# Split one-pass products and stacked remainders in the two nibble pipelines of a graph and FFN kernel

## The chip, the cores and the metric

The kernel runs on one core of one Trainium2 chip. The metric is the device time of one execution in microseconds (us). The engines are named as in the profile: PE is TensorE's matrix products, PEld its weight loads, DVE is VectorE, ACT is ScalarE, POOL is GpSimd, and SP is the engine that only issues DMAs. They run side by side and wait for each other by semaphores alone.

## What is computed

The reference adds four blocks to x, a matrix of 3125 nodes by 512 features, each on a layer norm of x: a graph attention (eight heads, softmax over the incoming edges), the nibble unit, a graph convolution of three layers, and a SwiGLU FFN with ternary weights. The change lies in the nibble unit:

```python
def _pipeline(h, W, b):                      # W: 3 x 160 x 160
    for i in range(3):
        h = jnp.einsum('bspd,od->bspo', h, W[i]) + b[i]
        if i < 2:
            h = jax.nn.relu(h)
    return h
...
y_add = _pipeline(x_ge, Wa, ba)
y_sub = _pipeline(x_ge, Ws, bs)
y = jnp.where(m_add[..., None, None], y_add, jnp.where(m_sub[..., None, None], y_sub, x_ge))
```

For each node, x_ge has two positions of 160 features, of which four can differ from zero (two decoded nibbles and two opcode values), and of the last layer only outputs 100 and 101 are used. So layer 1 is a contraction over five rows (four features and a one for the bias), layer 2 is 160 by 160, and layer 3 gives two numbers per position and pipeline. The result picks a one-hot that is added to x.

## The kernel before, in words

The 3125 nodes are 25 tiles (NT) of 125 nodes (T). The kernel is a sequence of stages, each a `with phase(nc)` block: place_edges, project, adjacency, attention, attention_out, nibble_pipelines, alu_out, gcn and swiglu. Within a stage each engine has a queue of its own, written out in the order in which it is to work; at the end of a stage all engines meet, and SP clears the semaphores of that stage one by one (L111), before the next one starts. So no work of one stage runs beside work of another.

attention_out (L1198) normalizes the attention's sums, applies Wff, adds the residual, and takes per tile what the nibble unit needs: nib (the decoded nibbles), marks and opc. SP loads one tile of x per turn there (L1241).

The weights of the nibble unit are loaded by SP at the end of its queue in place_edges (load_nibble_weights, L1388); PE waits for all of them (L300), turns W2 (L304), and DVE copies it from PSUM (L406). b2, the bias of layer 2, is loaded with one value per partition.

nibble_pipelines (L1404) works on groups of two tiles, which is 13 groups of 500 columns (2 tiles x 2 positions x 125 nodes), the last one of 250. DVE first builds feat (five values per node and position) from nib and opc. Then `over` runs a loop whose queue on each engine is a fixed order of steps, each for a group some turns older:

- DVE copies a group's features into fst (L1468).
- PE transposes them, four per group (L1531), then makes layer 1 for pipeline q = 0 (L1540), layer 2 for q = 0 of the group before (L1553), the same for q = 1, and layer 3 of the group before that (L1565). The 160 features are two parts of 128 and 32 (GE_PARTS), each with a contraction of 128 that is padded with zeros, so a group has 4 + 8 + 4 products, all in float32.
- ACT copies the transposed features from PSUM (L1487), rectifies layer 1 (L1494) and layer 2 with its bias (L1504), two instructions for each q, and copies layer 3 (L1513).

Layer 1 has a PSUM tile per q (ps1), layer 2 one for both (ps2). After the loop PE turns the results back in 50 small transposes (L1575), and DVE adds the last bias (L1477). In float32 each product shows in the trace as two records. In other stages the operands are split into a part rounded to fp32r (hi) and a remainder (lo), and product3 (L1683) sums lo x hi, hi x lo and hi x hi.

Of the kernel before, what the change touches and what calls it, by code (L numbers as in the profile page):

```python
# [26 lines left out]
P = 128  # L27
# [117 lines left out]
def build(nc, x, src, dst, Wk, bk, Wq, bq, Wv, bv, Wff, bff, Wa, ba, Ws, bs,  # L145
# [10 lines left out]
    with ExitStack() as whole:  # L156
# [29 lines left out]
        after_attention(nc, sb_in, ident, eps, x, Wff, bff, nibble_w, acc, rescale, q, dis, x2_d, g_d)  # L186
# [6 lines left out]
def place_edges(nc, sb_in, c, src, dst, key_d, nibble_w, Wa, ba, Ws, bs):  # L193
# [3 lines left out]
    with phase(nc) as sem, ExitStack() as ph:  # L197
# [41 lines left out]
        nibble_loads = 16 * 2 * (5 + 6 + 1)  # L239
# [944 lines left out]
def after_attention(nc, sb_in, ident, eps, x, Wff, bff, nibble_w, acc, rescale, x2, dis, x2_d, g_d):  # L1184
# [6 lines left out]
    attention_out(nc, sb_in, ident, eps, x, Wff, bff, acc, rescale, dis, x2, nib, marks, opc)  # L1191
    res = sb("res", [P, NT, 2, 2, 2])
    nibble_pipelines(nc, sb_in, ident, nibble_w, nib, opc, res)
    alu_out(nc, sb_in, eps, marks, res, acc, dis, x2, x2_d, g_d)
    feat_stack.close()


def attention_out(nc, sb_in, ident, eps, x, Wff, bff, acc, rescale, dis, x2, nib, marks, opc):  # L1198

    with phase(nc) as sem, ExitStack() as ph:  # L1200
# [34 lines left out]
        def _(sp):  # L1235
# [7 lines left out]
            over(sp, NT, (0, load))  # L1243

# [142 lines left out]

def load_nibble_weights(nc, sp, weights, w_in, Wa, ba, Ws, bs):  # L1388

    w1, w2n, w3, b2, b3 = (weights[k] for k in ("w1", "w2n", "w3", "b2", "b3"))  # L1390
    with nc.allow_non_contiguous_dma(reason="a few columns of small weights"):
        for q, (W, bias) in enumerate(((Wa, ba), (Ws, bs))):
# [3 lines left out]
            for n, o, m in GE_PARTS:  # L1396
                sp.dma_start(w2n[0:m, q, n, :], W[1, o:o + m, :]).then_inc(w_in, 16)
                sp.dma_start(w3[0:m, q, n, :], W[2, 100:102, o:o + m].rearrange("o d -> d o")).then_inc(w_in, 16)
                sp.dma_start(b2[0:m, q, n:n + 1], bias[1:2, o:o + m].rearrange("o d -> d o")).then_inc(w_in, 16)
            sp.dma_start(b3[:, q, :], bias[2:3, 100:102].to_broadcast([P, 2])).then_inc(w_in, 16)  # L1400
    return 2 * (5 + 6 + 1)


def nibble_pipelines(nc, sb_in, ident, weights, nib, opc, res):  # L1404
# [5 lines left out]
    NG = -(-NT // G)  # L1410

    def tiles_of(g):
        return NT - (NG - 1) * G if isinstance(g, int) and g == NG - 1 else G

    with phase(nc) as sem, ExitStack() as ph:
# [3 lines left out]
        feat = sb("feat", [P, NT + 1, 2, 5])  # L1419
        w1, w2, w3, b2, b3 = (weights[k] for k in ("w1", "w2", "w3", "b2", "b3"))  # L1420
        fst = sb("fst", [P, 2, G * 2, 5])
        fT = sb("fT", [P, 2, C])
        h1 = sb("h1", [P, 2, 2, 2, C])
        h2 = sb("h2", [P, 2, 2, 2, C])
        w1p = sb("w1p", [P, 2, GE])
        w3p = sb("w3p", [P, 2, 2, 4])
        r3T = sb("r3T", [4, NT * 2 * T])
# [4 lines left out]
        chain = sem("p5_chain")  # L1432
        padded, staged, f_psum, f_ready, w3_ready, l1, r1, l2, r2, l3, r3, r_psum = (
            sem("p5_" + n) for n in ("padded", "staged", "f_psum", "f_ready", "w3_ready", "l1", "r1", "l2", "r2", "l3", "r3",
                                     "r_psum"))
        block = ph.enter_context(nc.Block())

        @block.gpsimd
        def _(pool):
            nc.gpsimd.memset(w1p[:], 0.0).then_inc(padded, 1)  # L1440
            nc.gpsimd.memset(fT[:], 0.0).then_inc(padded, 1)
            pool.wait_ge(padded, 1)
            nc.gpsimd.tensor_copy(w1p[0:5], w1[0:5]).then_inc(padded, 1)
            nc.gpsimd.memset(h1[:, :, :, 1, :], 0.0).then_inc(padded, 1)
            nc.gpsimd.memset(h2[:, :, :, 1, :], 0.0).then_inc(padded, 1)

        @block.vector
        def _(dve):
            c = Chain(dve, chain)
            for first, end in ((GE - P, 64), (64, P)):  # L1450
                nc.vector.memset(w2[first:end, :, 1, :], 0.0)
            c.link(nc.vector.memset(w3p[:], 0.0))
            for q in range(2):
                for n, o, m in GE_PARTS:
                    t = nc.vector.tensor_copy(w3p[0:m, q, n, 2 * q:2 * q + 2], w3[0:m, q, n, :])
            t.then_inc(w3_ready, 1)
            c.link(nc.vector.memset(feat[:], 1.0))
            c.link(nc.vector.tensor_scalar(set_[0:T], nib[0:T], 0.0, None, ALU.is_gt))
            c.link(nc.vector.tensor_scalar(val[0:T], nib[0:T], -1.0, 16.0, ALU.mult, ALU.add))
            c.link(nc.vector.tensor_tensor(val[0:T], val[0:T], set_[0:T], ALU.mult))  # L1460
            for a in range(2):
                c.link(nc.vector.tensor_copy(feat[0:T, 0:NT, :, a], val[0:T, :, 2 * a:2 * a + 2]))
            for p in range(2):
                c.link(nc.vector.tensor_copy(feat[0:T, 0:NT, p, 2:4], opc[0:T]))
            def stage(g, s):
                dve.wait_ge(f_psum, g + 1)
                k = tiles_of(g)
                nc.vector.tensor_copy(fst[0:T, s, 0:k * 2, :].rearrange("p (t q) f -> p t (q f)", q=2),  # L1468
                                      feat[0:T, bass.ds(g * G, k), :, :].rearrange("p t q f -> p t (q f)")
                                      ).then_inc(staged, 1)  # L1470

            over(dve, NG, (0, stage), peel=1)
            dve.wait_ge(r_psum, 1)
            back = psF[0:T, 0:NT * 8].rearrange("p (t a q r) -> p t a q r", a=2, q=2, r=2)
            for q in range(2):
                for a in range(2):
                    nc.vector.tensor_tensor(res[0:T, :, q, a, :], back[:, :, a, q, :],  # L1477
                                            b3[0:T, q, :].rearrange("p (o r) -> p o r", o=1).to_broadcast([T, NT, 2]),
                                            ALU.add)

        @block.scalar
        def _(act):
            def features(g, s):
                act.wait_ge(f_psum, g + 3)
                act.wait_ge(l1, 2 * g + 2)
                cols = tiles_of(g) * 2 * T
                nc.scalar.copy(fT[0:5, s, 0:cols], psF[0:5, 0:cols]).then_inc(f_ready, 1)  # L1487

            def layer1(q):
                def rectify(g, s):  # L1490
                    act.wait_ge(l1, 2 * g + q + 5)
                    cols = tiles_of(g) * 2 * T
                    for n, o, m in GE_PARTS:
                        t = nc.scalar.activation(h1[0:m, s, q, n, 0:cols], ps1[0:m, q, n, 0:cols], ACT.Relu)  # L1494
                    t.then_inc(r1, 1)

                return rectify

            def layer2(q):
                def rectify(g, s):  # L1500
                    act.wait_ge(l2, 2 * g + q + 1)
                    cols = tiles_of(g) * 2 * T
                    for n, o, m in GE_PARTS:
                        t = nc.scalar.activation(h2[0:m, s, q, n, 0:cols], ps2[0:m, n, 0:cols], ACT.Relu,  # L1504
# [854 lines left out]
```

## Time and profile before

| | us |
|---|---|
| median of three runs | 4417.91 |
| the three runs | 4417.32 to 4423.23 |
| the profiled execution | 4423.33 |
| its span, from the first to the last instruction | 4421.6 |

| engine | busy us | share of the span |
|---|---|---|
| PE | 3629.2 | 82% |
| PEld | 2640.5 | 60% |
| DVE | 2547.8 | 58% |
| ACT | 1378.4 | 31% |
| POOL | 551.7 | 12% |

The mean granted clock of TensorE is 0.948 of full speed. A busy share is a mean over all stages; what binds one stage is read from that stretch alone. Matmuls are pipelined: the time from one start to the next says how fast they follow each other, while the duration of one record is longer.

### The profile page before, as it was taken

Reading aid. Unit: us, or ns where it says so; the run is one execution under the profiler, and the core shown is the slowest. Engines: PE = TensorE matmul, PEld = TensorE weight load, DVE = VectorE, ACT = ScalarE, POOL = GpSimd, SP = SyncE. Lnnn points to the kernel's source line nnn. Section 1 sums busy time; section 2 is a strip of 40 time slices with the busy share of each in tenths; the row PEclk is TensorE's granted clock in tenths of the full one; section 3 lists DMA queues with packets and bytes.
Section 4 is the critical chain, followed back from the end, with each engine's and each line's share of the span. In section 5 each row is a group of like instructions: output and inputs, shape, how many; then the busy total and the mean of one; then the engine's idle time right before and its main releaser. Section 6 shows DMA issues by size and latency. Waiting matters only on the chain. (4 is left out here: it accounts for less than half of the span.)

```text
span 4421.6 us, 62146 instructions
## 1 busy us (share of the span) xinstructions
PE 3629.2 (82%) x16639; PEld 2640.5 (60%) x16640; DVE 2547.8 (58%) x5654; ACT 1378.4 (31%) x4260; POOL 551.7 (12%) x543
## 2 busy tenths in 40 slices
PE   0178886776899999999569549989997998699999
PEld 0145554333555555555432238887896887698988
DVE  9777776887999999998760323342342321422221
ACT  0010000554778787878113211111111000321211
POOL 0000000001444444443330000000000000000000
PEclk9999998998999999999889769999998999799999
DMA  3120000224777777776100175575567543310100
GB/s 130 25 84 28 25 29 24 116 116 177 239 246 248 247 248 249 245 249 206 47 23 0 44 233 150 163 260 178 159 192 254 155 147 119 104 38 26 37 30 19
DMA packets 252779, 586.81 MB, mean 133 GB/s; under 512 B 24840, under 2 KB 120200, under 8 KB 251109
## 3 DMA queue, kind: packets, MB, share of 16 engines
q1 hardware_dynamic: 185829, 339.38, 23.7%
q0 software_dynamic: 66816, 245.68, 17.3%
q8 instruction: 80, 1.31, 0.1%
q14 instruction: 54, 0.44, 0.0%
HBM read 471.28 MB, written 113.69 MB: 132 GB/s over the span
## 5 line engine op out<-in xcount | busy, mean ns | idle before, releaser
L1854 PE MATMUL psA<-adj,x_hi 125*128 125x500 f32 (+1 forms) x2100 | 774.6, 369 | 134.4 <-DMA adj<-adj_d 133.9
L1854 PE MATMUL psA<-adj,x_lo 125*128 125x500 f32 (+1 forms) x2100 | 771.5, 367 | 0.0
L961 POOL DMA_INDIRECT t_kv<-kv_d,t_index x464 | 469.6, 1012 | 852.9 <-PE t_psA L1074 434.4
L1074 PE MATMUL t_psA<-t_kv,t_oh 128*125 128x261 f32 x1856 | 462.4, 391 | 64.5 <-DVE acc L1153 50.8
L1854 PEld LDWEIGHTS psA<-adj,x_hi 125*128 125x128 f32 x2100 | 398.2, 190 | 186.0 <-DMA adj<-adj_d 137.1
L1074 PEld LDWEIGHTS t_psA<-t_kv,t_oh 128*125 128x125 f32 x1856 | 332.2, 187 | 241.2 <-issue 94.5
L1002 ACT ACTIVATE t_kv<-t_kv 128x64 f32<-128x64 f32 x1856 | 466.8, 334 | 5.8 <-issue 5.8
L1057 PE MATMUL t_psQ<-q,t_ohT 125*128 x928 | 446.3, 603 | 0.3 <-issue 0.3
L1854 PEld LDWEIGHTS psA<-adj,x_lo 125*128 125x128 f32 x2100 | 398.4, 190 | 46.4
L1948 DVE TENSOR_TENSOR z_lo<-psA,z_hi 128x500 fp32r<-128x500 f32 (+1 forms) x84 | 46.5, 617 | 601.8 <-ACT z_hi L1902 601.8
L1100 DVE TENSOR_TENSOR t_kv<-t_psQ,t_kv 128x1024 f32<-128x1024 f32 x232 | 288.3, 1243 | 43.5 <-PE t_psQ L1057 42.5
L1902 ACT CAST z_hi<-psA 128x500 fp32r<-128x500 f32 (+1 forms) x84 | 38.6, 546 | 794.7 <-PE psA L1854 794.7
L1105 DVE TENSOR_REDUCE t_kv<-t_kv 128x16 f32<-128x1024 f32 x232 | 282.6, 1218 | 6.0
L790 PE MATMUL a_ps<-onehot 128*128 128x512 f16 x544 | 206.4, 418 | 89.5 <-DVE onehot L882 89.4
L880 DVE TENSOR_SCALAR onehot<-a_row,a_item_code 128x640 f16<-128x640 f16 x544 | 208.4, 383 | 41.9 <-PE a_ps L792 26.4
L1057 PEld LDWEIGHTS t_psQ<-q,t_ohT 125*128 125x128 f32 x928 | 158.7, 191 | 121.8 <-issue 116.8
L2216 DVE TENSOR_TENSOR hid<-sg,psU 128x376 f32<-128x376 f32 (+1 forms) x99 | 51.2, 518 | 268.5 <-ACT sg L2278 268.5
L503 DVE TENSOR_SCALAR p_hot<-chunk,chunk_of 128x464 f16<-128x464 f16 x416 | 140.6, 338 | 109.5 <-PE psS L586 107.7
L1685 PE MATMUL psM<-w_qkv_lo,yT_hi 128*125 128x512 f32 x300 | 139.9, 466 | 61.4 <-DVE q L537 61.4
L586 PE MATMUL psS<-p_hot 128*128 128x464 f16 x832 | 184.2, 366 | 0.0
L790 PEld LDWEIGHTS a_ps<-onehot 128*128 128x128 f16 x544 | 55.0, 101 | 179.7 <-issue 141.4
L2278 ACT ACTIVATE sg<-psG 128x376 f32<-128x376 f32 (+1 forms) x99 | 45.8, 462 | 364.7 <-PE psU L1687 364.6
(404 smaller groups left out, 6725.3 us busy)
## 6 DMA issues: line engine op xcount, KB each, us to landing
adj<-adj_d SPq DMA_DIRECT2D x300, 250.0 KB, 2.7
adj<-adj_d SPq DMA_DIRECT2D x225, 188.0 KB, 2.4
adj_d<-slab SPq DMA_DIRECT2D x4, 6250.0 KB
adj_d<-slab SPq DMA_DIRECT2D x3, 4700.0 KB
member<-key_d SPq DMA_DIRECT2D x8, 1664.0 KB, 19.6
hi_d<-st_hi SPq DMA_DIRECT2D x50, 256.0 KB, 2.0
lo_d<-st_lo SPq DMA_DIRECT2D x50, 256.0 KB, 2.3
x_hi<-hi_d SPq DMA_DIRECT2D x10, 1280.0 KB, 7.7
```

What stands on the lines that cost most here:

```text
L503: v.tensor_scalar(hot[:, r, 0:SC], chunk[:], chunk_of[:, k:k + 1], None, ALU.is_equal)
L586: t = nc.tensor.matmul(psS[:, a, 0:SC], hot[:, r, SC + a * P:SC + (a + 1) * P], hot[:, r, 0:SC], start=(k == 0), stop=(k == EC - 1))
L790: nc.tensor.matmul(ps[:, bass.ds(at, 512)], onehot[:, u % OR, WS:WS + P], onehot[:, u % OR, 0:512], start=False, stop=True, skip_group_che ...
L880: v.tensor_scalar(onehot[:, u % OR, 0:WS], row[:].rearrange("p q r -> p (q r)"), item_code[:, bass.ds(i + u, 1)], None, ALU.is_equal)
L961: nc.gpsimd.indirect_dma_start(kv[:, 2 * (u % U) + h, :], None, kv_d, bass.IndirectOffsetOnAxis(ap=index[:, u // MAC % 2, col:col + 1], ax ...
L1002: t = nc.scalar.mul(rows, rows, kv[:, k, D + 1 + h:D + 2 + h])
L1057: t = nc.tensor.matmul(psQ[:, u % 2, h, :], ohT[0:T, u % 2, h * P:(h + 1) * P], q[0:T, bass.ds(tile * D, D)], start=True, stop=True)
L1074: t = nc.tensor.matmul(psA[0:T, a, 0:AH], oh[:, u % U, h, :], kv[:, 2 * (u % U) + h, D + a * AH:D + (a + 1) * AH], start=(h == 0), stop=(h ...
L1100: v.tensor_tensor(rows, psQ[:, u % 2], rows, ALU.mult).then_inc(prod, 1)
L1105: v.tensor_reduce(kv[:, k:k + 2, D + 1:D + 1 + H], kv[:, k:k + 2, 0:D].rearrange("p c (h d) -> p c h d", h=H), AX.X, ALU.add).then_inc(red ...
L1685: nc.tensor.matmul(out, a[0], b[1], start=start, stop=False)
L1854: t = nc.tensor.matmul(psA[:, f, 0:w], xs[k][0:T, s, f * P:(f + 1) * P], ring[0:T, n % AR, 0:w], start=(s == 0 and k == 0), stop=(s == NT ...
```

## The change

The two pipelines work with fp32r operands. ACT writes the rectified result rounded to fp32r (h_hi), and DVE subtracts it from the rectified PSUM for the remainder (h_lo). The 32 features beyond 128 are computed three times by layer 1 and layer 2 (output parts of 128 and 96 columns), so that they stand in three groups of 32 partitions of one tile, h_st; in its middle group DVE puts their remainder. Against stacked weights (hi, hi, lo, and two rows for the bias of layer 2 with ones in h_st) one product of 98 rows gives all three terms for them and the bias. Layer 1 gets features stacked the same way, as hi, lo, hi (15 rows). So a layer-2 output part is four products, and layer 3 four for each q.

The stacked weights need copies of the weights on other partitions: at the end of SP's queue in attention_out 13 small DMAs make them, and SP waits for them. Masks by lane, the splitting of the weights and the stacking are done by ACT and DVE at the start of nibble_pipelines. The loops are written out in full instead of with `over`, with a semaphore per q and step. ps1 is now one tile for both q, ps2 one tile per q. fst, w1p, w3p, b2 and most of POOL's memsets go; r3T lies in acc.

```diff
             over(sp, NT, (0, load))
+            stack_nibble_weights(sp, nibble_w, stacks, stacked, ba, bs)
...
+def nibble_stacks(sb):
+    return dict(w1=sb("st_w1", [15, 2, GE]), w2=sb("st_w2", [BIAS + 2, 2, GE]), w3=sb("st_w3", [BIAS, 2, 2]))
+def stack_nibble_weights(sp, weights, stacks, stacked, ba, bs):
+    for c in range(3):
+        sp.dma_start(stacks["w1"][5 * c:5 * c + 5], weights["w1"][0:5]).then_inc(stacked, 16)
+        sp.dma_start(stacks["w2"][REM * c:REM * (c + 1)], weights["w2"][0:REM, :, 1, :]).then_inc(stacked, 16)
+        sp.dma_start(stacks["w3"][REM * c:REM * (c + 1)], weights["w3"][0:REM, :, 1, :]).then_inc(stacked, 16)
+    for c in range(2):
+        for q, bias in enumerate((ba, bs)):
+            sp.dma_start(stacks["w2"][BIAS + c:BIAS + c + 1, q, :], bias[1:2, :]).then_inc(stacked, 16)
+    sp.wait_ge(stacked, 16 * 13)
...
-        ps1 = ph.enter_context(nc.psum_tensor("ps1", [P, 2, 2, 512], F32))
-        ps2 = ph.enter_context(nc.psum_tensor("ps2", [P, 2, 512], F32))
+        ps1 = ph.enter_context(nc.psum_tensor("ps1", [P, 2, 512], F32))
+        ps2 = ph.enter_context(nc.psum_tensor("ps2", [P, 2, 2, 512], F32))
...
+            nc.gpsimd.iota(lane_i[:], [[0, 1]], base=0, channel_multiplier=1).then_inc(lane_ready, 1)
+            for w in (w3_hi, w3_lo, w3s):
+                nc.gpsimd.memset(w[:].bitcast(F32), 0.0).then_inc(blank, 1)
...
+            v.memset(feat[:], 1.0)
+            v.memset(h1_st[BIAS:BIAS + 2].bitcast(F32), 1.0).then_inc(ones_ready, 1)
...
+            c.link(v.tensor_copy(f_hi[0:T], feat[0:T]))
+            v.tensor_copy(f15[0:T, :, :, 0:5], f_hi[0:T].bitcast(F32))
+            v.tensor_copy(f15[0:T, :, :, 10:15], f_hi[0:T].bitcast(F32))
+            v.tensor_tensor(f15[0:T, :, :, 5:10], feat[0:T], f_hi[0:T].bitcast(F32), ALU.subtract).then_inc(f15_ready, 1)
+            def stack(k, raw, hi, lo, low, high, to, parts):
+                m = raw.shape[0]
+                dve.wait_ge(split, k)
+                c.link(v.tensor_tensor(lo[:], raw[:], hi[:].bitcast(F32), ALU.subtract))
+                c.link(v.tensor_scalar(lo[:], lo[:], low[0:m], None, ALU.mult))
+                for a, b, o in parts:
+                    t = v.scalar_tensor_tensor(out=to(o, b - a), in0=hi[:, :, a:b].bitcast(F32), scalar=high[0:m],
+                                               in1=lo[:, :, a:b], op0=ALU.mult, op1=ALU.add)
+                return t
+            wide = ((0, GE, 0), (P, GE, GE), (P, GE, GE + REM))
+            stack(1, stacks["w1"], s1_hi, s1_lo, low1, high1, lambda o, n: w1[:, :, o:o + n], wide).then_inc(w1_ready, 1)
...
+            def low(g, q, ps, done, hi, main, rest, ready):
+                s, n = g % 2, cols(g)
+                dve.wait_ge(hi[q], g + 1)
+                v.scalar_tensor_tensor(out=done[:, s, q, 0:n], in0=ps[:, 0, 0:n], scalar=0.0,
+                                       in1=main[:, s, q, 0:n].bitcast(F32), op0=ALU.max, op1=ALU.subtract)
+                mid = rest[REM:2 * REM, s, q, 0:n]
+                v.scalar_tensor_tensor(out=mid, in0=ps[REM:2 * REM, 1, 0:n], scalar=0.0, in1=mid.bitcast(F32),
+                                       op0=ALU.max, op1=ALU.subtract).then_inc(ready[q], 1)
+            for n in range(NG + 2):
+                for q in range(2):
+                    if 0 <= n - 1 < NG:
+                        low(n - 1, q, ps1, h1_lo, hi1, h1_hi, h1_st, lo1)
+                    if n == 1 and q == 0:
+                        third()
+                    if 0 <= n - 2 < NG:
+                        low(n - 2, q, ps2[:, q], h2_lo, hi2, h2_hi, h2_st, lo2)
...
+            def features(g):
+                act.wait_ge(f_psum, g + 1)
+                if g >= 2:
+                    act.wait_ge(l1[1], g - 1)
+                nc.scalar.copy(fT[:, g % 2, 0:cols(g)], psF[0:F, 0:cols(g)]).then_inc(f_ready, 1)
+            def high(g, q, ps, done, main, rest, ready):
+                s, n = g % 2, cols(g)
+                act.wait_ge(done[q], g + 1)
+                nc.scalar.activation(main[:, s, q, 0:n], ps[:, 0, 0:n], ACT.Relu)
+                nc.scalar.activation(rest[0:BIAS, s, q, 0:n], ps[0:BIAS, 1, 0:n], ACT.Relu).then_inc(ready[q], 1)
+            def results(g):
                 act.wait_ge(l3, g + 1)
+                nc.scalar.copy(r3T[:, g * C:g * C + cols(g)], ps3[0:4, 0:cols(g)]).then_inc(r3, 1)
+            for n in range(NG + 4):
+                if n < NG:
+                    features(n)
+                for q in range(2):
+                    if 0 <= n - 1 < NG:
+                        if n >= 3:
+                            act.wait_ge(l2[q], n - 2)
+                        high(n - 1, q, ps1, l1, h1_hi, h1_st, hi1)
+                    if 0 <= n - 2 < NG:
+                        if n >= 4:
+                            act.wait_ge(l3, n - 3)
+                        high(n - 2, q, ps2[:, q], l2, h2_hi, h2_st, hi2)
+                    if q == 0 and 0 <= n - 4 < NG:
+                        results(n - 4)
...
-            def layer2(q):
-                def products(g, s):
-                    cols = tiles_of(g) * 2 * T
-                    pe.wait_ge(r1, 2 * g + q + 3)
-                    pe.wait_ge(r2, 2 * g + q + 1)
-                    for n, o, m in GE_PARTS:
-                        for n1, o1, m1 in GE_PARTS:
-                            t = nc.tensor.matmul(ps2[0:m, n, 0:cols], w2[:, q, n1, o:o + m],
-                                                 h1[:, s, q, n1, 0:cols], start=(n1 == 0), stop=(n1 == 1))
-                    t.then_inc(l2, 1)
...
+            def layer1(g, q):
+                n = cols(g)
+                if q == 0:
+                    pe.wait_ge(f_ready, g + 1)
+                    if g:
+                        pe.wait_ge(lo1[1], g)
+                else:
+                    pe.wait_ge(lo1[0], g + 1)
+                for part, (a, b) in enumerate(((0, P), (P, OUT))):
+                    t = nc.tensor.matmul(ps1[0:b - a, part, 0:n], w1[:, q, a:b], fT[:, g % 2, 0:n], start=True, stop=True)
+                t.then_inc(l1[q], 1)
+            def sums(out, hi, lo, stacked, h_hi, h_lo, h_st, start, stop):
+                nc.tensor.matmul(out, lo, h_hi, start=start, stop=False)
+                nc.tensor.matmul(out, hi, h_lo, start=False, stop=False)
+                nc.tensor.matmul(out, stacked, h_st, start=False, stop=False)
+                return nc.tensor.matmul(out, hi, h_hi, start=False, stop=stop)
+            def layer2(g, q):
+                s, n = g % 2, cols(g)
+                pe.wait_ge(lo1[q], g + 1)
+                if g:
+                    pe.wait_ge(lo2[q], g)
+                for part, (a, b) in enumerate(((0, P), (P, OUT))):
+                    t = sums(ps2[0:b - a, q, part, 0:n], w2_hi[:, q, a:b], w2_lo[:, q, a:b], w2s[:, q, a:b],
+                             h1_hi[:, s, q, 0:n], h1_lo[:, s, q, 0:n], h1_st[:, s, q, 0:n], True, True)
+                t.then_inc(l2[q], 1)
+            def layer3(g):
+                s, n = g % 2, cols(g)
+                if g:
+                    pe.wait_ge(r3, g)
                 for q in range(2):
+                    pe.wait_ge(lo2[q], g + 1)
+                    t = sums(ps3[0:4, 0:n], w3_hi[:, q], w3_lo[:, q], w3s[:, q], h2_hi[:, s, q, 0:n],
+                             h2_lo[:, s, q, 0:n], h2_st[:, s, q, 0:n], q == 0, q == 1)
                 t.then_inc(l3, 1)
+            pe.wait_ge(f15_ready, 1)
+            features(0)
+            pe.wait_ge(w1_ready, 1)
+            pe.wait_ge(ones_ready, 1)
+            for n in range(1, NG + 3):
+                if n < NG:
+                    features(n)
+                if n - 1 < NG:
+                    layer1(n - 1, 0)
+                if n == 2:
+                    pe.wait_ge(w2_ready, 1)
+                if 0 <= n - 2 < NG:
+                    layer2(n - 2, 0)
+                if n == 3:
+                    pe.wait_ge(w3_ready, 1)
+                if 0 <= n - 3 < NG:
+                    layer3(n - 3)
+                if n - 1 < NG:
+                    layer1(n - 1, 1)
+                if 0 <= n - 2 < NG:
+                    layer2(n - 2, 1)
```

## Rows read from the trace of the kernel before

**Rows 1.** The page's part 1: engine, busy us, share of the span, instructions.

```profile
PE 3629.2 (82%) x16639; PEld 2640.5 (60%) x16640; DVE 2547.8 (58%) x5654; ACT 1378.4 (31%) x4260; POOL 551.7 (12%) x543
```

**Rows 2.** Stretches of 20 us: start, length, busy time of engines, granted clock, DMA.

```profile
2240.00:2260.00 20.00, 13.10 (x53) 9.36 (x53) 18.84 (x36) 2.62 (x6) 7.62 (x7) 0.91 0.13 38
...
2260.00:2280.00 20.00, 9.67 (x40) 6.79 (x40) 17.04 (x38) 2.33 (x6) 8.64 (x7) 0.96 0.09 26
...
2300.00:2320.00 20.00, 20.00 (x50) 5.39 (x48) 0.35 (x2) 8.77 (x16) 0.00 (x0) 1.00 0.00 0
```

**Rows 3.** The loop by time: start, length, engine, line, operation, tiles, count.

```profile
2342.17 0.59 PE L1531 MATMUL psF<-ident,fst 125*5 125x125 f32 x4
...
2344.49 3.74 PE L1553 MATMUL ps<-h,w 128*128 128x500 f32 x8
...
2344.59 1.04 ACT L1494 ACTIVATE h<-ps 128x500 f32<-128x500 f32 x2 [0.68 <-PE ps L1540]
...
2357.17 0.59 PE L1531 MATMUL psF<-ident,fst 125*5 125x125 f32 x4
```

**Rows 4.** By time, the seam before the nibble stage and its start.

```profile
2282.21 0.15 DVE L1368 COPY opc<-y 125x2 f32<-125x2 f32 x1
...
2284.12 0.36 POOL L1440 MEMSET w1p<- 128x320 f32 x1 [1.85 <-POOLq L111]
...
2294.71 5.87 PE L1540 MATMUL ps<-fT,w1p 128*128 128x500 f32 x8
```

**Rows 5.** By time, the nibble stage's end and the next one's start.

```profile
2486.78 7.79 PE L1575 MATMUL psF<-ident,r3T 4*125 4x4 f32 x50 [0.45 <-ACT r3T L1513]
...
2494.61 0.56 DVE L1477 TENSOR_TENSOR res<-psF,b 125x50 f32<-125x50 f32 x4 [76.62 <-PE psF L1575]
...
2496.42 0.14 POOL L1605 IOTA iota_i<- 128x16 int32 x1 [207.25 <-POOLq L111]
```

**Rows 6.** By time, first and last of 17 GCN products, 500 columns.

```profile
2719.76 0.39 PE L1854 MATMUL psA<-adj,x_hi 125*128 125x500 f32 x1
...
2723.41 0.39 PE L1854 MATMUL psA<-adj,x_hi 125*128 125x500 f32 x1
```

**Rows 7.** DVE groups, whole span: shapes, count, busy us, mean ns, idle before.

```profile
L1968 DVE SCALAR_TENSOR_TENSOR h<-psM,dis,bias 125x512 f32<-125x512 f32 x75 | 56.2, 751 | 118.9 <-PE psM L1687 68.4 <-DMA x_d<-h 28.4 <-issue 21.6
...
L1948 DVE TENSOR_TENSOR z_lo<-psA,z_hi 128x500 fp32r<-128x500 f32 x48 | 29.2, 672 | 381.8 <-ACT z_hi L1902 381.8
```

**Rows 8.** The chain of waits: start, length, engine, tile, line.

```profile
4206.46 0.51 ACT hT_hi L2272
...
4206.99 0.56 DVE hT_lo L2209
```

**Rows 9.** By time, PE behind its wait in the SwiGLU stage.

```profile
4207.68 0.49 PE L1685 MATMUL psD<-wdT_lo,hT_hi 128*125 128x512 f32 x1 [1.92 <-DVE hT_lo L2209]
...
4208.00 0.40 PE L1686 MATMUL psD<-wdT_hi,hT_lo 128*125 128x512 f32 x1
```

**Rows 10.** DVE groups of two stages, GCN and nibble.

```profile
L1981 DVE MEMSET st_hi<- 128x1024 f32 x1 | 0.9, 912 | 21.4 <-PEq L111 21.4
...
L1462 DVE COPY feat<-nib_val 125x50 f32<-125x50 f32 x2 | 0.5, 242 | 0.1
```

**Rows 11.** By time, first and last of five products in attention_out.

```profile
2248.13 0.63 PE L1686 MATMUL psM<-w_ff_hi,attT_lo 128*125 128x512 f32 x1
...
2249.84 0.63 PE L1687 MATMUL psM<-w_ff_hi,attT_hi 128*125 128x512 f32 x1
```

**Rows 12.** SP's DMA issues by time, place_edges and attention_out.

```profile
20.57 13.78 SPq L1394 DMA_DIRECT2D w<-in_L_ffn_Wa  x4
...
50.65 2.45 SPq L1394 DMA_DIRECT2D w<-in_L_ffn_Ws  x4
...
2242.05 24.90 SPq L1241 DMA_DIRECT2D xt<-in_x  x5
```

**Rows 13.** Tile w2n: count, ns min/median/max, first and last start, forms.

```profile
L304 PE MATMUL pw<-ident,w2n x8: 231/352/474, 185.9 to 188.0; 128*128 128x128 f32 x2, 32*128 32x32 f32 x2, 128*32 128x128 f32 x2, 32*32 32x32 f32 x2
```

More of the change, by code:

```diff
@@ L1410, in nibble_pipelines, with cols @@
     NG = -(-NT // G)
-    def tiles_of(g):
-        return NT - (NG - 1) * G if isinstance(g, int) and g == NG - 1 else G
+    F = 15
+    def cols(g):
+        return min(G, NT - g * G) * 2 * T
     with phase(nc) as sem, ExitStack() as ph:
@@ L1418, in nibble_pipelines @@
         val = sb("nib_val", [P, NT, 4])
[L1419 to L1427, printed above, removed]
+        feat = sb("feat", [P, NT, 2, 5])
+        f_hi = sb("f_hi", [P, NT, 2, 5], F32R)
@@ L1436, in nibble_pipelines @@
+        l1, hi1, lo1, l2, hi2, lo2 = ([sem(f"p5_{n}{q}") for q in range(2)]
+                                      for n in ("l1", "hi1", "lo1", "l2", "hi2", "lo2"))
         block = ph.enter_context(nc.Block())
@@ L1447, in _ @@
+            for w in (w3_hi, w3_lo, w3s):
+                nc.gpsimd.memset(w[:].bitcast(F32), 0.0).then_inc(blank, 1)
         @block.vector
         def _(dve):
+            v = nc.vector
             c = Chain(dve, chain)
[L1450 to L1453, printed above, removed]
-                for n, o, m in GE_PARTS:
-                    t = nc.vector.tensor_copy(w3p[0:m, q, n, 2 * q:2 * q + 2], w3[0:m, q, n, :])
@@ L1465, in stage @@
[L1465 to L1472, printed above, removed]
+                t = v.tensor_copy(feat[0:T, :, p, 2:4], opc[0:T])
+            c.link(t)
@@ L1499, in layer2 @@
-            def layer2(q):
[L1500 to L1504, printed above, removed]
-                                                 bias=b2[0:m, q, n:n + 1])
-                    t.then_inc(r2, 1)
-                return rectify
-            def results(g, s):
-                act.wait_ge(l3, g + 1)
-                cols = tiles_of(g) * 2 * T
-                nc.scalar.copy(r3T[:, bass.ds(g * C, cols)], ps3[0:4, 0:cols]).then_inc(r3, 1)
@@ L1515, in _ @@
-            act.wait_ge(padded, 5)
-            over(act, NG, (0, features), (4, results), (1, layer1(0)), (2, layer2(0)), (1, layer1(1)), (2, layer2(1)), peel=1)
+            nc.scalar.copy(s1_hi[:], stacks["w1"][:]).then_inc(split, 1)
+            nc.scalar.copy(s2_hi[:], stacks["w2"][:]).then_inc(split, 1)
+            for a, b, o in ((0, GE, 0), (P, GE, GE), (P, GE, GE + REM)):
+                t = nc.scalar.copy(w2_hi[:, :, o:o + b - a], weights["w2"][:, :, 0, a:b])
+            t.then_inc(split, 1)
@@ new lines, in _ @@
+            act.wait_ge(blank, 3)
+            nc.scalar.copy(s3_hi[:], stacks["w3"][:])
+            for q in range(2):
+                t = nc.scalar.copy(w3_hi[:, q, 2 * q:2 * q + 2], weights["w3"][:, q, 0])
+            t.then_inc(split, 1)
+            def features(g):
[8 more added lines that the diff above has]
+                nc.scalar.activation(rest[0:BIAS, s, q, 0:n], ps[0:BIAS, 1, 0:n], ACT.Relu).then_inc(ready[q], 1)
@@ L1559, in layer3, with features @@
-            def layer3(g, s):
-                cols = tiles_of(g) * 2 * T
-                pe.wait_ge(r2, 2 * g + 3)
-                pe.wait_ge(r3, g + 1)
+            def features(g):
+                if g:
+                    pe.wait_ge(f_ready, g)
+                for j in range(cols(g) // T):
+                    t = nc.tensor.transpose(psF[0:F, j * T:(j + 1) * T], f15[0:T, g * G + j // 2, j % 2, :],
+                                            ident[0:T, 0:T])
+                t.then_inc(f_psum, 1)
```

152 lines of the change are left out of this document (74 added, 78 removed).

## The prediction

> **What bounds the kernel now.** On the page TensorE (PE) is busy for 82% of the span [rows 1], but that is a mean over nine stages, and the change lies in one of them, so I read that stage alone. The table of stretches [rows 2] shows it from 2284 to 2496 us: from 2300 us on PE is busy 20.00 us of every 20, at a granted clock of 1.00 (the 2.4 GHz level), and VectorE (DVE), GpSimd (POOL) and the DMA engines do nothing. So nothing from another stage overlaps this one, and each microsecond that it loses leaves the span. One turn of the loop [rows 3] gives the size: transposes start at 2342.17 and again at 2357.17 us, 15.00 us for one group of two tiles, of which there are 13 (the last half as wide). In it each product of 500 float32 columns stands as two records of some 0.42 us: layer 2's four products of one pipeline are eight records and 3.74 us. ScalarE (ACT) works 8.77 of those 20 us. The stage starts at 2284.12 us, makes its first layer-1 product at 2294.71 [rows 4], and its last DVE result ends at 2495.17 [rows 5]: 211.05 us.
>
> **The change, part by part.**
> *Products.* A group had 16 float32 products; it gets 28 with fp32r operands: 4 for layer 1 (operands stacked along the contraction, 15 rows), 16 for layer 2 (four per output part), 8 for layer 3. The GCN stage runs fp32r products of the same 500 columns: 17 follow each other from 2719.76 to 2723.41 us, a step of 3.65/16 = 0.228 us [rows 6], weight loads hidden under them. So 28 x 0.228 = 6.38 us, and with four transposes (0.42 us between the starts of the first transpose and the next product [rows 3], 0.59 in full) 6.8 to 7.0 us of PE for a group instead of 15.0.
>
> *Rectifying.* ACT keeps its ten instructions: four pairs of two at 1.04 us a pair [rows 3], and two copies at about half a pair, 5.2 us. DVE, idle until now, gets eight SCALAR_TENSOR_TENSORs of 500 columns with PSUM as one source. No such instruction of 500 columns is in the trace; the nearest are the subtraction of z_hi from PSUM at 0.672 and a SCALAR_TENSOR_TENSOR of 512 columns from PSUM at 0.751 us [rows 7]. I take 0.69 on average, 1.38 a pair (bounds 1.26, with the next starting 0.08 before the end, and 1.50): 5.5 us a group. PE stays the fullest engine.
>
> *The waits between them.* Layer 1's PSUM tile, two buffers for q = 0 and 1 until now, becomes one. Hence a ring: PE's layer 1 for q = 1 must be rectified by ACT and subtracted by DVE before PE may write layer 1 of the next group for q = 0; and behind that wait PE's queue holds layer 2, layer 3 and the other layer 1. The hand-overs are in the SwiGLU stage [rows 8, 9]: ACT to DVE 0.02 us (4206.97 to 4206.99), DVE to PE 0.13 (4207.55 to 4207.68), and the first product behind a wait takes 0.32 us to the next start, not 0.23. The ring: 0.13 + 0.32 + 0.23 (layer 1, q = 0) + 16 x 0.228 = 3.65 (layer 2 of q = 0, layer 3) + 0.23 + 0.39 (layer 1, q = 1, to its end) + 0.04 + 1.04 (ACT pair) + 0.03 + 1.38 (DVE pair) = 7.44 us. In the last 3 us of it PE does layer 2 for q = 1 and the transposes (2.3 us), so it waits some 0.5 us a group. The other half, q = 0 to q = 1, has 3.65 us of PE work over about 2.6 us of ACT and DVE, plus ACT's copy of the features (0.56): 0.5 us of slack. What is late next, when the float32 products go, is therefore this ring; I take 7.45 us a group, between 6.9 (PE alone) and 8.5 (ACT still in layer 2's pair, 1.04 us, when layer 1 for q = 1 is ready).
>
> The Trainium skill (VectorE: DVE Perf Modes, section "Two Vector instructions with no wait between them") speaks against the ring: a Vector instruction whose operands start in another group of 32 partitions than the one before is held until that has ended. Each second DVE instruction here works on partitions 32 to 63, so no start would overlap; by that the ring is 0.1 us longer and the stage some 1.3 us. No row of this trace shows it.
>
> *Start and end of the stage.* DVE builds the stacked features: a memset of 2 x 2000 values (1.8 us, from 0.912 us for 1024), one of 250 (0.28) and some 19 small instructions at about 0.24 [rows 10], 6.7 us; then the first stacked weights, three instructions of 320 and two of 64 elements, at 0.672 us per 500, 1.6 us. PE's first transposes run at half clock, about 1 us each group. The first layer-1 product comes at 9.4 us after the stage's start (before: 10.59). Group 0 is alone in the ring: twice a product pair at half clock (1.0), ACT 1.04 and DVE 1.38 with their hand-overs, 7.2 us; the next iteration has layer 2, at half clock (0.425 us a product [rows 11]) in its first half, 8.2 us. Then ten full turns, 74.5. Draining: 6.1 (last group half as wide), 4.4 and 2.7 us of products waiting for ACT and DVE, 0.4 for the last copy. The 50 transposes and four additions at the end stay: 0.4 + 7.8 + 0.6 [rows 5]. Sum: 9.4 + 15.4 + 74.5 + 13.6 + 8.8 = 121.7 us, 89.3 less than 211.05.
>
> *Semaphores.* Each stage clears its own at its end. From attention_out to this stage 1.76 us pass with 22 of them [rows 4], from this stage to the next 1.25 us with 13 [rows 5]: 0.057 us each. The stage gets 26 and attention_out one more: +0.8 us.
>
> *The stacked copies.* SyncE (SP) issues 13 small DMAs after its last load of x. Those loads stand from 2242.05 to 2266.95 us; small ones in the first stage cost 2.45 us for four, 0.61 each [rows 12]. So 13 x 0.61 = 8 us, done at 2275, and even with a landing of 5 us before 2282.36, where DVE ends attention_out [rows 4]: hidden under the last three tiles. At the worst row, 13.78 us for four behind the large loads of that stage, they take 44.8 us and the stage starts 30 us late; here only one load of x is in front, so I take zero. The four loads of b2 that go are at nothing too: they are issued around 50 us, and PE takes the nibble weights at 185.9 [rows 13]. POOL's memsets shrink to three of a few columns, on no path.
>
> *Sum.* -89.3 + 0.8 = -88.5 us. The profiled execution took 4423.33 us (span 4421.6): 4334.8. It stands 5.4 us above the median of 4417.91, from which I forecast 4329.4 us, in the text 4329.
>
> **Rivals.**
> *A: the clock falls back.* Short waits in each turn might take PE to 1.2 GHz. At 0.425 us a product the group takes 28 x 0.425 + 1.0 = 12.9 us; 12.5 groups x 5.45 us = 68 us given back: 4397. For it: in attention_out, where PE waits 1 to 3 us per tile, the clock is 0.91 to 0.96 [rows 2, 11], and five products in a row run at half rate. Against it: there PE works 10 to 13 of 20 us, here over 90% of the turn, and at half clock it would wait for nobody, just as in today's loop, where the clock is 1.00. Chance 0.07. The Trainium skill (TensorE: Matmul & The Clock Gate, section "A second HAM failure mode: psum-queue depth-cycling") describes this: brief idling between groups of matmuls moves the clock to and fro. Rows 2 bear it out only at the smaller share of work.
>
> *B: SP's copies are late.* 30 us at most: up to 4359. Against it the 7 us of margin above. Chance 0.03.
>
> *C: ACT or DVE sets the pace.* If ACT's order (layer 1, layer 2, results, layer 1, layer 2) leaves each layer-1 pair behind a layer-2 pair, the turn grows from 7.45 to 8.5 or, with both halves of the ring late, 9.5 us: 13 to 26 us more, 4342 to 4355. Chance 0.10.
>
> *D: slower than before.* All three engines in one chain: if every hand-over stopped the other two, a group would be PE 7.0 + ACT 5.2 + DVE 5.5 = 17.7 us, 10.25 over the ring: 12.5 x 10.25 = 128 us, 4457. It decides from 7.45 + 88.5/12.5 = 14.5 us a group on. The two buffers of h1 and h2 and the order of PE's queue, in which a product's group is two turns old by layer 2, speak against it. Chance 0.02.
>
> *E: faster.* Ring at PE's 6.9 us and a start at full clock (4 us): 4318 or a little below. Chance 0.08. The Trainium skill (the same page, "Back-to-back issue gap") has 2.5 ns over the columns at 2.4 GHz, 0.211 us for 500; the row's 0.228 differs, and the row decides. By the page the ring would be 0.34 us and the stage 4 us shorter.
>
> **How the numbers follow.** The forecast, 7.0 to 8.2 us a group, has 0.70, its own range 4321 to 4341. To hold 8 in 10 the range takes in E and the lower part of C and of B: 4316 to 4350. Left out are A, D, most of B and C's far end. 0.2% of this kernel, 9 us, is about what a measurement can tell from no change. All but D lie beyond it on the fast side: faster 0.97, same 0.01, slower 0.02.
>
> **What would show it.** In the changed kernel the stage should be about 122 us long, the loop's transposes 7.4 us apart, and products of 500 columns 0.228 us apart at a granted clock of 1.00. PE should have one wait of about 0.5 us a turn, before layer 1 for q = 0, released by DVE; DVE should be busy some 5.5 us and ACT 5.2 us of it. The gap from attention_out to the stage should stay under 2 us and be released by no DMA. A clock near 0.5 would mean A, an SP wait at the seam B, waits before layer 1 for both q C. A turn that is not bound by the ring at all, or a time outside 4316 to 4350, would make the prediction wrong.

## The result, and the profile after

The changed kernel takes 4356.22 us (median of 4; 4353.0 to 4358.77) beside 4417.61 us for the kernel before: ratio 0.9861, 95% interval 0.9849 to 0.9872. It is 61.4 us faster, and 27 us slower than the forecast of 4329; it also lies outside the range of 4316 to 4350. The profiled execution took 4353.0 us (span 4351.3).

The stage is 148.4 us long, from 2279.05 us (ACT's first cast) to 2427.42 (DVE's last addition); forecast 121.7, before 211.05 [rows 4, 5]. The rest of the program differed by 8 us between the two profiled executions (this stage started 5.1 us earlier in the one of after), and the medians don't show that: the stage's 62.7 us less, with 0.7 more in the seam behind it, make 62.0 beside the 61.4 of the medians.

Stretches of 10 us of the kernel after: start and end, length, busy time of PE, PEld, DVE, ACT, POOL, granted clock, DMA.

```profile
2280.00:2290.00 10.00, 3.15 (x10) 1.28 (x10) 8.81 (x34) 2.99 (x10) 0.00 (x0) 0.50 0.00 2
2290.00:2300.00 10.00, 7.13 (x17) 3.84 (x18) 4.68 (x12) 2.72 (x6) 0.00 (x0) 0.50 0.00 0
2300.00:2310.00 10.00, 10.00 (x35) 5.49 (x35) 6.71 (x10) 5.47 (x11) 0.00 (x0) 0.79 0.00 0
2310.00:2320.00 10.00, 8.10 (x35) 4.43 (x35) 5.45 (x9) 5.23 (x11) 0.00 (x0) 1.00 0.00 0
...
2410.00:2420.00 10.00, 7.50 (x43) 5.72 (x43) 2.84 (x6) 2.21 (x7) 0.00 (x0) 0.84 0.00 0
2420.00:2430.00 10.00, 6.83 (x33) 6.74 (x33) 1.11 (x7) 0.00 (x0) 0.14 (x1) 0.50 0.01 2
```

In the loop before, PE was busy for the whole of such a stretch [rows 2]. Now it is busy for 8.1 us of 10, DVE and ACT for little more than 5, and the clock is 1.00 (2.4 GHz): nothing is full, so something waits. The loop by time shows where; a turn is the time from one group's first product to the same product of the next group.

```profile
2322.42 0.69 PE L1628 MATMUL ps<-fT,w_st 15*128 15x500 f32 x2 [0.24 <-DVE h_st L1547]
...
2323.04 0.49 PE L1632 MATMUL ps<-h_hi,w_lo 128*128 128x500 f32 x1
...
2323.37 0.39 PE L1633 MATMUL ps<-h_lo,w_hi 128*128 128x500 f32 x1
...
2324.73 0.39 PE L1635 MATMUL ps<-h_hi,w_hi 128*96 128x500 f32 x1
...
2325.21 0.59 ACT L1587 ACTIVATE h_hi<-ps 128x500 fp32r<-128x500 f32 x1 [0.92 <-PE ps L1635]
2325.69 0.57 ACT L1588 ACTIVATE h_st<-ps 96x500 fp32r<-96x500 f32 x1
2326.16 0.55 ACT L1592 COPY acc<-ps 4x500 f32<-4x500 f32 x1
...
2326.76 0.39 PE L1632 MATMUL ps<-h_hi,w_lo 128*4 128x500 f32 x1 [1.65 <-ACT acc L1592]
...
2328.66 0.72 PE L1628 MATMUL ps<-fT,w_st 15*128 15x500 f32 x2
...
2332.08 0.69 PE L1628 MATMUL ps<-fT,w_st 15*128 15x500 f32 x2 [0.26 <-DVE h_st L1547]
```

One turn is 2322.42 to 2332.08: 9.66 us, 9.70 on the mean, where 7.45 was forecast. PE's products run at the forecast step of 0.23 us. But when layer 2 of q = 0 has ended, PE starts layer 3 (the products 128 x 4) only at 2326.76, 2.03 us after the last start and not 0.23. Layer 3 writes the one PSUM tile `ps3`, and so waits until ACT has copied the group before out of it. That copy (L1592) is behind the pair L1587, L1588 in ACT's queue, and this pair rectifies the layer 2 that PE has just made. So in each turn PE waits for ACT to finish with PE's own last product, and then for a copy whose input has been ready for most of a turn (layer 3's last product of the turn before started at 2318.69). The waits of the stage (engine and line waiting, releaser; us in total, times, longest) give it the largest share of what PE waits for inside the loop:

```profile
DVE h_lo L1544 <- ACT h_st L1588: 56.2, 39, 2.9
ACT h_hi L1587 <- PE ps L1628: 34.5, 14, 2.8
ACT h_hi L1587 <- PE ps L1635: 29.8, 25, 3.0
...
PE ps L1632 <- ACT acc L1592: 19.3, 12, 1.9
...
PE ps L1628 <- DVE h_st L1547: 7.4, 12, 2.5
```

The end of the stage by time:

```profile
2426.86 0.56 DVE L1562 TENSOR_TENSOR res<-psF,b 125x50 f32<-125x50 f32 x4 [11.54 <-PE psF L1680]
2429.35 0.14 POOL L1710 IOTA iota_i<- 128x16 int32 x1 [150.04 <-POOLq L111]
```

Its 50 transposes took 10.35 us (from 2416.47) where they had taken 7.79 [rows 5]; the stretches above show the clock falling to 0.50 under them. The seam behind it is 1.93 us (1.25 before; +0.74 was forecast).

### The profile page after: what moved, and what is told of

Its sections match the earlier page's. It is cut to its first block and busy times, and to the rows that moved or that the text cites. A ratio compares the mean times of both kernels' runs of the same rounds, so it can differ in the third digit from the quotient of the medians.

```text
span 4351.3 us, 62063 instructions
## 1 busy us (share of the span) xinstructions
PE 3542.7 (81%) x16587; PEld 2646.8 (61%) x16588; DVE 2615.9 (60%) x5770; ACT 1373.7 (32%) x4268; POOL 546.8 (13%) x542
```

## The experiments

Each time is given with its distance from the kernel before in the same series. That kernel took 4420.19 us in the series with the copy first, layer 3 last, layer 3 split and the partitions 0 to 31, and 4418.4 in the series with the other four; the changed kernel stands at -61.4.

**The copy first in ACT's turn.** Theory R: the wait for the copy is the loss.

```
             for n in range(NG + 4):
+                if 0 <= n - 4 < NG:
+                    results(n - 4)
                 if n < NG:
                     features(n)
...
-                    if q == 0 and 0 <= n - 4 < NG:
-                        results(n - 4)
```

> Only ACT's order is changed: the copy of layer 3's results of four turns ago stands at the head of ACT's turn, not behind its layer-2 pair for q = 0. Theory R (PE's layer 3 waits for that copy, and the copy waits behind ACT's layer-2 pair, which needs PE's layer 2 of the same turn; 1.8 us between the last layer-2 start and layer 3, in 12 turns): the gap goes, a turn falls from 9.70 to about 7.9 us, the time from 4356 to about 4335. Rival C (ACT's or DVE's pace or hand-overs set the turn, the copy only shows it): ACT has the same work and now 0.55 us more ahead of layer 1 for q = 0, so the turn stays above 9.2 us and the time above 4350.

Measured 4337.51 us (-82.7; ratio 0.9811, 0.9795 to 0.9827). Two lines of its waits, and its loop by time:

```profile
PE ps L1628 <- DVE h_st L1547: 7.3, 12, 2.5
...
PE ps L1632 <- ACT acc L1592: 1.9, 2, 1.2
```

```profile
2333.57 0.59 PE L1615 MATMUL psF<-ident,f 125*15 125x125 f32 x4
2334.41 0.69 PE L1628 MATMUL ps<-fT,w_st 15*128 15x500 f32 x2 [0.25 <-DVE h_st L1547]
2335.03 0.49 PE L1632 MATMUL ps<-h_hi,w_lo 128*128 128x500 f32 x1
2335.36 0.39 PE L1633 MATMUL ps<-h_lo,w_hi 128*128 128x500 f32 x1
...
2338.53 0.39 PE L1635 MATMUL ps<-h_hi,w_hi 128*4 128x500 f32 x1
2338.84 0.72 PE L1628 MATMUL ps<-fT,w_st 15*128 15x500 f32 x2
2339.50 0.50 PE L1632 MATMUL ps<-h_hi,w_lo 128*128 128x500 f32 x1
...
2341.43 0.59 PE L1615 MATMUL psF<-ident,f 125*15 125x125 f32 x4
```

The wait goes from 19.3 us to 1.9 and the turn from 9.70 to 7.86 us. Moving two lines of ACT's order, with the same instructions, brings 21 us. This shows the cause.

**Layer 3 last in PE's turn.** There it stood in the kernel before; the change had moved it up behind layer 2 of q = 0.

```
-                if 0 <= n - 3 < NG:
-                    layer3(n - 3)
                 if n - 1 < NG:
                     layer1(n - 1, 1)
                 if 0 <= n - 2 < NG:
                     layer2(n - 2, 1)
+                if 0 <= n - 3 < NG:
+                    layer3(n - 3)
```

> ACT's order as in the changed kernel; PE makes layer 3 at the end of its turn, behind layer 2 for q = 1, when the copy has long been done. Theory R: the 1.8 us gap goes, but layer 1 for q = 1 now stands only layer 2 (1.9 us) behind layer 1 for q = 0 and waits some 0.8 us for DVE: a turn of about 8.4 us, the time about 4341. Rival C: the turn stays above 9.2 us, the time above 4350.

Measured 4336.86 us (-83.3; 0.9793 to 0.9826 as a ratio), turn 8.20 us. The wait for the copy is 0.7 us in all, and layer 1 of q = 1 now waits instead, since only layer 2 is left to cover its ring half. The turn is 0.34 us longer than in the run before, but the end of the stage is shorter: its 50 transposes take 7.5 us and 8.7 in the run before (one profile each), and the drain before them, in which the last groups leave the loop, has its products closer together.

**Layer 3 split on both sides of layer 1(q = 1)**, on top of the first experiment.

```
                 if 0 <= n - 3 < NG:
-                    layer3(n - 3)
+                    layer3(n - 3, 0)
                 if n - 1 < NG:
                     layer1(n - 1, 1)
+                if 0 <= n - 3 < NG:
+                    layer3(n - 3, 1)
```

> As e1_results_first, and PE makes the second half of layer 3 (q = 1) behind layer 1 for q = 1, so that each half of the ring on layer 1's PSUM tile has about 3 us of other products beside it. If, with the copy out of the way, the ring of layer 1 for q = 1, ACT, DVE and layer 1 for q = 0 binds, as the prediction had it, PE's wait before layer 1 for q = 0 shrinks and the turn is 7.4 to 7.6 us, the time 4328 to 4332. If PE's products and the extra 0.1 to 0.2 us at each change of section bind, the turn stays where e1_results_first has it, and so does the time.

Measured 4337.99 us (-82.2), turn 7.98: no gain. The loop by time:

```profile
2334.16 0.72 PE L1628 MATMUL ps<-fT,w_st 15*128 15x500 f32 x2
...
2334.85 0.55 ACT L1592 COPY acc<-ps 4x500 f32<-4x500 f32 x1
...
2335.30 0.56 ACT L1582 CAST fT<-psF 15x500 fp32r<-15x500 f32 x1
...
2335.77 0.57 ACT L1587 ACTIVATE h_hi<-ps 128x500 fp32r<-128x500 f32 x1
...
2338.26 0.71 PE L1628 MATMUL ps<-fT,w_st 15*128 15x500 f32 x2 [0.46 <-DVE h_st L1547]
```

The first layer 1 no longer waits, the second does, by 0.46 us. Two copies at the head of ACT's turn keep the pair of layer 1 until 2335.77. The wait had only changed sides.

**Layer 1 first in ACT's turn**, the copies behind it, on top of the split.

```
                 for q in range(2):
...
+                    if q == 0 and 0 < n < NG:
+                        features(n)
+                    if q == 0 and 0 <= n - 4 < NG:
+                        results(n - 4)
```

> Layer 3's two halves stand on both sides of layer 1(q = 1), as in e2_split_layer3, and ACT rectifies layer 1(q = 0) first in its turn, the copies of features and results behind it. Theory: what is left of the turn in e1 (7.86 us) is PE's own 7.6 and 0.25 of waiting before layer 1(q = 0); with 12 products on each side of the ring neither half waits, the turn is 7.6 us, and the time 2.6 us under e1: about 4335. Rival: ACT's queue hands the delay on (high of layer 2 now behind two copies), some layer waits for it, and the turn stays at 7.9 to 8.0: 4337 to 4340.

Measured 4338.32 us (-80.1), turn 7.73. Neither layer 1 waits for DVE in the loop any more; 0.25 us a turn went to layer 3, which waits for the copy again. The loop gained 1.3 us over the first experiment and the end lost as much: the transposes at the end took 9.9 us and not 8.7. The theory's 7.6 was not reached, and in time there is no gain.

**Fewer waits of PE**, on top of the first experiment: four a turn, each covered by an earlier one of the same queue.

```
                 if q == 0:
-                    pe.wait_ge(f_ready, g + 1)
+                    if g == NG - 1:
+                        pe.wait_ge(f_ready, g + 1)
...
-                pe.wait_ge(lo1[q], g + 1)
+                if q and g == NG - 1:
+                    pe.wait_ge(lo1[q], g + 1)
...
-                    pe.wait_ge(lo2[q], g + 1)
+                    if q or g == NG - 1:
+                        pe.wait_ge(lo2[q], g + 1)
```

> e1 without those waits of PE that an earlier wait of PE's own queue covers (four a turn: features for layer 1, layer-1 halves for layer 2 twice, layer-2 half 0 for layer 3). Theory W: a wait that is already met still costs PE some 0.05 us where a section starts, so that the 0.1 to 0.2 us by which the first product of each section is late are in part these: turn 7.66, 4335. Rival: only the stop between sections counts, and each section keeps one wait: turn 7.86 and 4337.5, no change.

Measured 4336.43 us (-82.0), turn 7.78: 0.08 less, and no gain in time. All of it lies between the transposes and layer 1 (0.75 us for 0.84); the steps from layer 1 to layer 2 (0.65) and behind layer 2's first product (0.33) are what they were. Theory W falls but for this one place, where PE also waits for DVE, and the two aren't told apart.

**DVE's second subtraction on partitions 0 to 31.** It subtracts on other rows there, so this kernel's remainders are not those of the reference.

```
-                mid = rest[REM:2 * REM, s, q, 0:n]
-                v.scalar_tensor_tensor(out=mid, in0=ps[REM:2 * REM, 1, 0:n], scalar=0.0, in1=mid.bitcast(F32),
+                mid = rest[0:REM, s, q, 0:n]
+                v.scalar_tensor_tensor(out=mid, in0=ps[0:REM, 1, 0:n], scalar=0.0, in1=mid.bitcast(F32),
```

> The changed kernel with DVE's second subtraction of each pair on partitions 0 to 31 instead of 32 to 63, so that the remainder lies on the wrong rows of the stacked tile (this part of the computation is changed). If an instruction is held where its first partition differs from the one before, the starts of a pair move together from 0.69 to about 0.60 us, and a ring has 0.1 to 0.2 us less. If not, the starts stay 0.69 us apart. The time changes by under 3 us either way.

Measured 4351.79 us (one run; -68.4), turn 9.55 us in the median, where the kernel after has 9.67. By time, DVE of this kernel and then of the kernel after:

```profile
2335.89 0.68 DVE L1544 SCALAR_TENSOR_TENSOR h_lo<-ps,h_hi 128x500 fp32r<-128x500 f32 x1
2336.48 0.65 DVE L1547 SCALAR_TENSOR_TENSOR h_st<-ps,h_st 32x500 fp32r<-32x500 f32 x1
```

```profile
2324.33 0.68 DVE L1544 SCALAR_TENSOR_TENSOR h_lo<-ps,h_hi 128x500 fp32r<-128x500 f32 x1
...
2325.02 0.67 DVE L1547 SCALAR_TENSOR_TENSOR h_st<-ps,h_st 32x500 fp32r<-32x500 f32 x1
```

The second starts 0.59 us after the first, 0.09 before its end; on partitions 32 to 63 it starts 0.69 after, when the first has ended. This is the rule of the Trainium skill that the prediction weighed (VectorE: DVE Perf Modes, "Two Vector instructions with no wait between them"), and the runs bear it out: 0.10 us a pair, 0.12 a turn. The forecast's 1.38 us a pair stands beside 1.36 measured. What the single time says beyond that is open: in the profile the stage is no shorter (148.6 us and 148.4), because one turn took 11.37 us. There PE waited for the copy for 1.94 us (1.65 in the turns around it), and behind the wait the clock was at half, 0.50 in 2358 to 2360 us; layer 3's products are 0.42 us apart:

```profile
2357.60 0.58 PE L1632 MATMUL ps<-h_hi,w_lo 128*4 128x500 f32 x1 [1.94 <-ACT acc L1592]
2357.98 0.62 PE L1633 MATMUL ps<-h_lo,w_hi 128*4 128x500 f32 x1
2358.40 0.62 PE L1634 MATMUL ps<-h_st,w_st 96*4 96x500 f32 x1
```

The kernel after has a wait of 1.94 us too, before 2356.12, and keeps a clock of 1.00 behind it.

**Products that keep PE busy**, in the changed kernel with its own order: 11 of the identity before the first transposes, 9 in the first two turns, 6 in the drain; their output is not used.

```
+            def warm(k, out):
+                for _ in range(k):
+                    nc.tensor.matmul(out, ident[:], ident[:], start=True, stop=True)
...
+            warm(11, early)
             pe.wait_ge(f15_ready, 1)
...
+            warm(2, late)
             pe.wait_ge(r3, NG)
```

> The changed kernel, with products of the identity (128 columns, results unused) in PE's idle stretches: 11 before the first transposes, 9 in the first two turns, 6 in the drain. Theory: the half clock (1.2 GHz) of the first two turns and of the 50 transposes at the end makes the fill 3.5 us and the end 2.6 us longer; with PE kept busy both go: 4350. Rival 1: the 50 transposes of 4 columns let the clock fall by themselves: only the fill gains, 4352.5. Rival 2: the added products stand in the way and nothing is gained: 4356 or more.

Measured 4353.48 us (-64.9). The end transposes (line, shapes, count, busy us, mean ns) and the stretches:

```profile
L1693 PE MATMUL psF<-ident,acc 4*125 4x4 f32 x50 | 7.0, 272 | 0.0
```

```profile
2278.00:2284.00 6.00, 4.71 (x22) 4.74 (x22) 3.89 (x18) 1.75 (x8) 0.25 (x4) 0.50 0.01 3
2284.00:2288.00 4.00, 2.10 (x12) 0.96 (x11) 3.83 (x13) 1.13 (x2) 0.00 (x0) 0.92 0.00 0
2288.00:2290.00 2.00, 2.00 (x9) 1.73 (x9) 1.67 (x7) 1.06 (x2) 0.00 (x0) 0.50 0.00 0
2290.00:2300.00 10.00, 9.88 (x29) 6.34 (x29) 4.40 (x12) 3.01 (x6) 0.00 (x0) 0.50 0.00 0
2300.00:2304.00 4.00, 4.00 (x10) 2.43 (x9) 2.70 (x4) 1.67 (x4) 0.00 (x0) 0.50 0.00 0
2304.00:2310.00 6.00, 6.00 (x26) 3.00 (x24) 4.03 (x6) 3.50 (x7) 0.00 (x0) 0.96 0.00 0
...
2410.00:2420.00 10.00, 8.85 (x69) 7.19 (x69) 2.83 (x6) 2.19 (x7) 0.00 (x0) 1.00 0.01 2
...
2420.00:2425.00 5.00, 3.43 (x20) 3.34 (x19) 0.56 (x4) 0.00 (x0) 0.00 (x0) 0.55 0.00 0
```

In time the 3.5 us over the changed kernel are within the intervals (0.9838 to 0.9868 beside 0.9849 to 0.9872). In the profile rival 1's outcome is the wrong way round. The end gains: 7.0 us for the 50 transposes and not 10.35, at a clock of 1.00 until 2420. But behind 2420 the clock falls here too, with PE busy on transposes alone, and so it did in the kernel before (0.50 from 2490 us on, inside the transposes of [rows 5]). So what rival 1 gave as its reason, a clock that falls under the transposes, does occur; the run with the added products has the fall later. The fill, the first turns until every section of the loop has work, gains 0.2 us: the third layer 1(q = 0) starts 25.5 us into the stage, 25.8 in the kernel after. The clock rose for 2284 to 2288, when the added products had ended and PE, waiting for DVE, was busy for 2.10 of 4 us. It went back to half behind that, and stayed there up to 2304 although PE was now busy for 9.88 of 10 us.

**All together.** The split, ACT's order, the fewer waits and the added products.

> All together: the order of e5_balanced, the fewer waits of e6_fewer_waits and the added products of e8_warm. If the three gains add: 4335 - 1 - 5 = 4329, the time that was forecast for the change; if the clock's part doesn't come, 4334.

Measured 4332.93 us (4328.94 to 4334.36; -85.5; ratio 0.9804, 0.9791 to 0.9817), turn 7.72, end transposes 6.3 us. It beats the changed kernel by 24 us by these distances, and it is the fastest of all; over the first experiment its lead of 3 us is within the intervals. The first experiment's two moved lines are what brings most of it.

## Why the prediction was wrong

The sign held; the ring did not. The miss of the stage is 26.7 us, of which 20.7 lie in the loop:

- *The half of the ring taken as slack: +16.6 in the loop, +2.3 in the drain.* The step that failed is this one: "The other half, q = 0 to q = 1, has 3.65 us of PE work over about 2.6 us of ACT and DVE ... 0.5 us of slack." Half of that work is layer 3, which isn't free to run there: it waits for `ps3`, thus for ACT's copy, thus for ACT's pair of layer 2. I took its 8 products at their step and did not walk through the wait in front of them. From the first product of layer 2 to the layer 1 behind layer 3, for which the sum had 16 x 0.228 = 3.65 us, 5.62 us pass (2323.04 to 2328.66), and 3.81 with the copy first (2335.03 to 2338.84). When a step moves, each queue that it passes has to be asked what it holds, and the diff moved layer 3 from the end of PE's turn to its middle; in its old place the wait is 0.7 us in all, as the run with layer 3 last showed. Nine of the ten turns carry 1.85 us more than in the first experiment; the drain there takes 14.1 us, the forecast's 14.0, and 16.4 in the kernel after.
- *PE alone: 7.5 us a turn (the 7.73 of the run with layer 1 first, less its 0.25 of waiting) and not 6.9; +4.1 over ten turns.* With the copy out of the way the turn is 7.86 and not 7.45. From 28 products at 0.23 us and the transposes I left out what a change of section costs: layer 1's two products take 0.62 to 0.65 us to the next start and not 0.46, the first product of layer 2 takes 0.33, layer 3 to layer 1 takes 0.31, and four transposes 0.52 and not 0.42. PE, not the ring, then sets nearly all of the turn.
- *The fill: 17.4 us and not 15.4.* The first of its two iterations took 7.57 us (7.2 forecast). The second took 9.80 (8.2), because PE was at half clock for the second half of layer 2 as well, eight products at 0.42 and not 0.23 us.
- *The 50 transposes at the end: 10.35 us and not 7.8.* They were taken over from a kernel whose PE was busy for 5.58 of the 6.70 us before 2486.7; the granted clock is 0.70 over its 50 transposes. Here PE is busy for 3.95 of 6 us before 2416, and the clock is 0.52 over them; with products in the pauses they took 7.0 at 0.79. That the pauses are the reason is not shown beyond these profiles, one for each kernel: the runs with the copy first and with layer 1 first have nearly the same drain (22.0 and 21.5 us from the last full group's layer 1, PE busy for 18.9 in both) and take 8.7 and 9.9.
- *The start: 8.4 us and not 9.4.* The sum is then -1.0 + 2.0 + 16.6 + 4.1 + 2.3 + 2.6 = 26.6.

What held: the step of 0.23 us, the pair on DVE (1.36 for 1.38), the seam behind the stage (+0.68 for +0.74), and SP's copies: the last is issued at 2269.45 us, 9.6 us before the stage, and the seam in front of it is 1.78 us as before (1.76). So rival B is out. Rival A did not come in the kernel after: PE waits about 1.9 us in each turn, and the clock stays at 1.00. The argument against A, PE at work for over 90% of the turn, did not hold, though; it is 8.1 us of 10. And in one turn of the run on partitions 0 to 31 the clock did fall behind this wait, which made that turn 1.8 us longer. What decides between the two is not shown. The Trainium skill's warning on brief idling between groups (TensorE: Matmul & The Clock Gate, "A second HAM failure mode: psum-queue depth-cycling") did not come true in the kernel after at 8.1 us of 10; that one turn is the only place in the loops where a profile here shows it.

Rival C (0.10) came nearest: it named ACT's order and a turn of up to 9.5 us, 4355. But it put the delay into the rectifying of layer 1, with waits before layer 1 of both q. The trace shows layer 1 of q = 1 right behind layer 3, with no wait of its own, ACT waiting for it (34.5 us in 14 waits), and 0.24 us of waiting before layer 1 of q = 0. What is late is ACT's copy, and who waits is layer 3. Its chance was too small, and the range should have held its whole span, though 4355 is still 1 us under the time: the prediction had seen that ACT's order mattered, and bound the range at its lower half.

Open is why in the run with the added products the clock stays at half from 2288 to 2304 under a busy PE. The time between layer 1 and the next section (0.65 for 0.46) isn't explained either: it is the same with fewer waits and behind either layer. The first experiment's trace shows one thing more: into and out of layer 1, with its operand of 15 rows, the next weight load (PEld) starts at most 0.03 us ahead of its product; from layer 2 to layer 3, where PE has waits as well, it starts 0.22 us ahead, and the step stays 0.23.

```profile
2335.03 0.19 PEld L1632 LDWEIGHTS ps<-h_hi,w_lo 128*128 128x128 f32 x1 [0.38 <-issue]
2335.03 0.49 PE L1632 MATMUL ps<-h_hi,w_lo 128*128 128x500 f32 x1
...
2336.74 0.09 PEld L1632 LDWEIGHTS ps<-h_hi,w_lo 128*4 128x4 f32 x1
...
2336.96 0.39 PE L1632 MATMUL ps<-h_hi,w_lo 128*4 128x500 f32 x1
```

## What to carry to other kernels

Walk through a loop that several engines share with every wait in it, also those that guard a buffer's reuse and stand in lines that the diff hardly touches: for each product ask what must have freed its output, and what is queued ahead of that. A short copy with an early input belongs ahead of the long work that depends on this turn's product. When engines are all at half or four fifths and nothing is full, look for the wait whose releaser had its input long before.

## What was not expected of the hardware

- With products added ahead of the fill PE was granted 0.92 of the clock from 2284 to 2288 us while it waited for about half of that time (busy 2.10 of 4 us), and then half clock (1.2 GHz) from 2288 to 2304 us while busy 9.88 of 10 us; the moment from which it had full clock, about 2304 us, did not move.
- Fifty transposes of 4 columns, with PE busy throughout, take 6.3 to 10.6 us: the granted clock is 0.50 at their end in each of these profiles, and 0.88 (all together) to 0.50 (partitions 0 to 31) on the mean over them.
